# Graph network of four layers: three edge-sum layers run along 512 runs of edges instead of 128

**Trace summary.** How to read it: one execution, slowest core, us unless ns; L and a number is a source line. 1 busy time by engine, 2 the same in 40 slices (tenths; PEclk the granted TensorE clock), 3 DMA queues, 4 the chain that set the end, 5 groups by cost and what they waited for, 6 DMA issues and landing times.

```text
span 9042.1 us, 97603 instructions
## 1 busy us (share of the span) xinstructions
PE 2036.7 (23%) x13394; PEld 1902.1 (21%) x13395; DVE 5709.2 (63%) x12101; ACT 3157.2 (35%) x10870; POOL 6750.4 (75%) x6606
## 2 busy tenths in 40 slices
PE   0000000006666666666664000000003000000003
PEld 0000000004566666666664000000002000000002
DVE  6666656556677777777777555555556555555555
ACT  1111111113677777777775222222221111111111
POOL 6777777774788888888886777777775777777775
PEclk6555555557555555555555555555555555555555
DMA  5232222233777777777775222222222222222222
GB/s 125 80 81 80 81 77 81 82 82 118 215 220 220 219 222 222 222 220 222 222 223 158 65 67 65 65 66 66 65 65 52 65 65 65 66 66 65 65 66 56
DMA packets 914483, 1046.83 MB, mean 116 GB/s; under 512 B 156552, under 2 KB 696165, under 8 KB 911238
## 3 DMA queue, kind: packets, MB, share of 16 engines
q0 software_dynamic: 291200, 549.54, 25.0%
q1 hardware_dynamic: 623237, 496.78, 17.4%
HBM read 692.47 MB, written 354.78 MB: 116 GB/s over the span
## 4 chain that ended last, share of the span: by engine, by line
POOL 69%; issue 27%; DVE 1%; POOLq 1%; PE 1%; DMA 1%; ACT 0%; ACTq 0%; SPq 0%; DVEq 0%
POOL lanes L644 48%; POOL arena L644 19%; POOL lanes L634 1%; POOLq L664 1%; POOL arena L624 0%; POOLq L660 0%; PE ps L1456 0%; DVE arena L1212 0%; POOL arena L612 0%; DVE arena L1208 0%; PE ps L1509 0%; PE ps L1504 0%; DMA lanes<-table,idx 0%; DMA x<-in_x 0%; POOLq L679 0%
## 5 line engine op out<-in xcount | busy, mean ns | idle before, releaser
L644 POOL DMA_INDIRECT lanes<-table,idx x4689 | 4452.9, 950 | 1535.6 <-issue 1428.0
L1124 DVE TENSOR_SCALAR ps<-arena,scal 128x96 f32<-128x96 f32 (+1 forms) x4689 | 1511.5, 322 | 1760.0 <-ACT ps L783 817.4
L644 POOL DMA_INDIRECT arena<-table,idx x1664 | 2074.8, 1247 | 515.9 <-issue 509.7
L720 ACT COPY idx<-src_rows 128x4 int32 (+1 forms) x1173 | 224.7, 193 | 4665.4 <-DMA lanes<-table,idx 4660.1
L1127 DVE SCALAR_TENSOR_TENSOR arena<-arena,scal,ps 128x128 f32<-128x128 f32 (+1 forms) x4689 | 1641.2, 350 | 165.9 <-DVE ps L1124 0.3
L1431 PE MATMUL ps<-tT,next_onehot 128*128 128x512 f32 (+1 forms) x42 | 23.8, 733 | 5969.8 <-DVE tT L1190 5969.8
L1431 PEld LDWEIGHTS ps<-tT,next_onehot 128*128 128x128 f32 x42 | 10.4, 255 | 5983.3 <-DVE tT L1190 3961.6
L1422 PE MATMUL ps<-lanes 128*128 128x32 f32 x3328 | 791.4, 402 | 890.4 <-DVE lanes L1326 890.4
L1555 PE MATMUL ps<-t,arena 128*128 x3328 | 955.5, 402 | 0.0
L1422 PEld LDWEIGHTS ps<-lanes 128*128 128x128 f32 x3328 | 750.1, 330 | 917.6 <-issue 917.6
L1555 PEld LDWEIGHTS ps<-t,arena 128*128 128x128 f32 x3328 | 858.8, 318 | 0.0
(11 more groups left out here) (224 smaller groups left out, 3541.8 us busy)
## 6 DMA issues: line engine op xcount, KB each, us to landing
running_sums<-arena SPq DMA_DIRECT2D x780, 256.0 KB
arena<-step_rows SPq DMA_DIRECT2D x416, 256.0 KB, 4.3
running_sums<-arena SPq DMA_DIRECT2D x390, 272.0 KB
lanes<-table,idx POOLq DMA_INDIRECT x4689, 2.4
arena<-table,idx POOLq DMA_INDIRECT x1664, 4.4
table<-arena SPq DMA_DIRECT2D x24, 1088.0 KB
lanes<-in_edge_attr SPq DMA_DIRECT2D x368, 64.0 KB
table<-h SPq DMA_DIRECT2D x18, 256.0 KB, 2.4
```

The lines of the kernel that those rows point to most:

```text
L644: pool.indirect_dma_start(out=into, out_offset=None, in_=tableD[l], in_offset=bass.IndirectOffsetOnAxis(ap=index, axis=0)).then_inc(there, 16)
L720: nc.scalar.copy(idx[:, k % RING, :], idxS[:, bass.ds(i * ROUND + k * HB, HB)]).then_inc(wide_idx_ready, 1)
L1124: ts(terms[:, w:KEEP * w], prev[:, 0:(KEEP - 1) * w], scal[:, k, 1, u:u + 1], None, ALU.mult).then_inc(link, 1)
```

**Starting point.**

- time before, median of 3 runs: 9035.57 us (9028.76 to 9039.58)
- profiled execution: 9043.96 us, span 9042.1 us
- PE busy: 2036.7 us (23%)
- VectorE (DVE) busy: 5709.2 us (63%)
- ScalarE (ACT) busy: 3157.2 us (35%)
- GpSimd (POOL) busy: 6750.4 us (75%)
- chain that ended last, by engine: POOL 69%, issue 27%, DVE 1%, PE 1%, DMA 1%

**Task.**

```python
edge_index = jnp.stack([src, dst])
h = jnp.maximum(_layernorm(x, axis=-1), 0.0)
x = x + _L0_gnn_ref(h, edge_attr_32, src, dst, W0, b0, eps0)   # segment_sum(relu(h[src] + edge_attr), dst), then linear
h = jnp.maximum(_layernorm(x, axis=-1), 0.0)
x = x + _L1_gnn_ref(h, ..., src, dst, edge_type_86)            # relational attention layer; the diff leaves it as it is
h = jnp.maximum(_layernorm(x, axis=-1), 0.0)
x = x + _L2_gnn_ref(h, edge_index, edge_weight, W2, b2)        # segment_sum(edge_weight * h[src], dst), then linear, relu
h = jnp.maximum(_layernorm(x, axis=-1), 0.0)
x = x + _L3_gnn_ref(h, src, dst, W3, b3)                       # segment_sum(h[src], dst), then linear
```

**Change tried.** A partition now holds four runs of 391 edges (`SUB = 4`, `STEPS = 391`, 512 runs in all). A step is one edge of each of the 512 runs, so it covers four tiles: the gathers stay at 128 rows each, while a VectorE instruction of the chain works on four running sums per partition, 512 or 544 elements wide. The step has three VectorE instructions in place of two per tile: the running sums are multiplied by a mask into `held`, a second multiplication by the opposite mask moves the older sums one place on, into PSUM beside the new terms, and the two are added. The masks are made by VectorE in PSUM. Layer 2's edge weights are multiplied by VectorE (`weigh`) and no longer by ScalarE. Index copies, attribute loads, writes of the running sums and the waits of GpSimd go by groups of four steps (16 tiles); the ring holds four groups instead of eight lots, and the running sums two groups. With 512 runs there are four times as many ends to add: `run_ends` works for each of the four runs, `toadd` is made bank by bank in two buffers, and `place_ends` does four accumulating matmuls per bank.

```diff
-T4 = WIDE_LOTS * HB
-RING = 8
...
+SUB = 4
+STEPS = -(-N_EDGES // (P * SUB))
...
+UB = 4
+NG = -(-STEPS // UB)
+PAD = NG * UB
+LAST_LOTS = STEPS - (NG - 1) * UB
+TILE16 = SUB * 16
+RING = 4
+ROUNDS, REST = NG // RING, NG % RING
 TURN = {0: 0, 2: 1, 3: 2}
 WIDTH = {0: D + 2, 2: D, 3: D}
...
         ringA, fours = {}, {}
         for l in (0, 2, 3):
-            ringA[l], G1 = in_arena(0, (ROUND, KEEP * WIDTH[0]), "p (h u f) -> p h u f", h=RING, u=HB)
-            ringA[l] = ringA[l][:, :, :, 0:KEEP * WIDTH[l]]
+            ringA[l], G1 = in_arena(0, (2, SUB, UB, KEEP * WIDTH[0]), "p (g s u f) -> p g s u f", g=2, s=SUB, u=UB)
+            if l:
+                ringA[l] = arena[:, 0:2 * SUB * UB * KEEP * D].rearrange("p (g s u f) -> p g s u f", g=2, s=SUB, u=UB)
             fours[l] = arena[:, G1:G1 + QB * KEEP * WIDTH[l]].rearrange("p (B f) -> p B f", B=QB)
...
+        held, G4 = in_arena(G3, (SUB, KEEP * WIDTH[0]), "p (s f) -> p s f", s=SUB)
...
-        toadd = tT[:, :].rearrange("p (B f) -> p B f", B=QB)
+        toadd = []
+        for n in range(2):
+            v, G12 = in_arena(G12, (SUB, 4 * 4 * D), "p (s B f) -> p s B f", s=SUB, B=4)
+            toadd.append(v)
...
+        masks = ps[:, 4 * BANK:4 * BANK + 2 * 2 * SUB * UB].rearrange("p (g a s u) -> p g a s u", g=2, a=2, s=SUB)
...
             def put_sums(l, i, k):
 
-                w, nt = KEEP * WIDTH[l], tiles_of(i, k)
-                sp.wait_ge(link, link_count(l, i, k, nt))
-                sp.dma_start(sumsD[l].rearrange("(p t) f -> p t f", p=P)[:, bass.ds(i * ROUND + k * HB, nt), :],
-                             ringA[l][:, k, 0:nt]).then_inc(ring_moved[k], 16)
+                n = lots_of(i, k)
+                sp.wait_ge(link[UB - 1], link_count(l, i, k, 3))
+                sp.dma_start(sumsD[l].rearrange("(p s t) f -> p s t f", s=SUB, t=STEPS)
+                             [:, :, bass.ds(i * (RING * UB) + k * UB, n), :].rearrange("p s t f -> p s (t f)"),
+                             ringA[l][:, k % 2, :, 0:n].rearrange("p s u f -> p s (u f)")).then_inc(sums_out[k % 2], 16)
...
-                def wide(i, lots):
-
-                    for k in range(lots):
-                        n = pool.to_reg(lot_count(l, i, k))
+                def wide(i, groups):
+
+                    for k in range(groups):
+                        n = pool.to_reg(group_count(l, i, k))
                         pool.wait_ge(written[0], written[1])
                         pool.wait_ge(wide_idx_ready, n)
 
-                        pool.wait_ge(total_ready if l == 0 else filled, n)
-                        for u in range(tiles_of(i, k)):
-                            gather(grow[:, k, u, :], idx[:, k, u:u + 1], wide_gathered[k])
+                        pool.wait_ge(total_ready if l == 0 else filled[UB - 1], n)
+                        for u in range(lots_of(i, k)):
+                            for run in range(SUB):
+                                gather(grow[:, k, run, u, :], idx[:, k, run, u:u + 1], wide_gathered[k])
...
-            def fill(l, i, k, ahead):
+            def terms(l, i, k, ahead):
 
                 act.wait_ge(wide_gathered[k], gathered_count(l, i, k))
                 if ahead:
-                    wide_lot(i, k + RING)
-                act.wait_ge(link, link_count(l, i, k - 1, 0))
-                m = same[:, bass.ds(i * ROUND + k * HB, HB)]
-                nc.scalar.copy(scal[:, k, 0, :], m)
-                nc.scalar.activation(scal[:, k, 1, :], m, ACT.Relu, scale=-1.0, bias=ones[:, 0:1])
-                to = new(l, k)
-                if l == 0:
-                    nc.scalar.copy(to[:, :, :, D:D + 2], fresh2[:, bass.ds(i * (ROUND // 2) + k * (HB // 2), HB // 2)])
-                    act.wait_ge(total_ready, i * RING + (k + 1 + RING))
-                    nc.scalar.activation(to[:, :, :, 0:D], total[:, k % LOTS].rearrange("p (b j) f -> p b j f", b=2), ACT.Relu
-                                         ).then_inc(filled, 1)
-                elif l == 2:
-                    for u in range(HB):
-                        last = nc.scalar.activation(to[:, u // 2, u % 2, 0:D], grow[:, k, u], ACT.Copy,
-                                                    scale=wgt[:, bass.ds(i * ROUND + (k * HB + u), 1)])
-                    last.then_inc(filled, 1)
-                else:
-                    nc.scalar.copy(to[:, :, :, 0:D], grow[:, k].rearrange("p (b j) f -> p b j f", b=2)).then_inc(filled, 1)
-
-            def lots(l):
+                    wide_rows(i, k + RING)
+                if l < 3:
+                    act.wait_ge(total_ready, i * RING + (TURN[l] * NG + k + 1 + RING))
+                of = attr if l == 0 else grow
+                for u in range(UB):
+                    act.wait_ge(link[(u + 2) % UB], link_count(l, i, k, 3 if u >= 2 else 0))
+                    to = new(l, u)
+                    if l == 0:
+                        nc.scalar.copy(to[:, :, :, D:D + 2], by_pairs(fresh[:, :, bass.ds(i * (RING * UB) + (k * UB + u), 1), :]
+                                                                     .rearrange("p s t a -> p s (t a)")))
+                    nc.scalar.activation(to[:, :, :, 0:D], by_pairs(of[:, k, :, u]), ACT.Relu if l == 0 else ACT.Copy
+                                         ).then_inc(filled[u], 1)
+
...
-            def chain(l, i, k):
-
-                w = WIDTH[l]
-                dve.wait_ge(filled, i * RING + (BEFORE[l] + k + 1 + RING))
-                if l:
-                    dve.wait_ge(ring_moved[k], written_count(l, i, k))
-                for u in range(tiles_of(i, k)):
-                    prev = ringA[l][:, k, u - 1] if u else ringA[l][:, (k - 1) % RING, HB - 1]
-                    terms = new(l, k)[:, u // 2, u % 2]
-                    dve.wait_ge(link, link_count(l, i, k, u))
-                    ts(terms[:, w:KEEP * w], prev[:, 0:(KEEP - 1) * w], scal[:, k, 1, u:u + 1], None, ALU.mult
-                       ).then_inc(link, 1)
-                    dve.wait_ge(link, link_count(l, i, k, u) + 1)
...
+            def mask(i, k):
+
+                of = same[:, :, bass.ds(i * (RING * UB) + k * UB, UB)]
+                cp(masks[:, k % 2, 0], of)
+                return ts(masks[:, k % 2, 1], of, -1.0, 1.0, ALU.mult, ALU.add)
+
+            def per_run(l, k, a, u, places):
+
+                return masks[:, k % 2, a, :, u:u + 1].rearrange("p (b j) a -> p b j a", b=2).to_broadcast(
+                    [P, 2, 2, places * WIDTH[l]])
+
+            def chain(l, i, k, ahead):
+
+                w, now = WIDTH[l], ringA[l][:, k % 2]
+                last_one, both, this_one = (number(link_count(l, i, k, n)) for n in (0, 2, 3))
+                there = number(group_count(l, i, k) + RING)
+                written = number(written_count(l, i, k))
+                hold = by_pairs(held[:, :, 0:KEEP * w])
+                for u in range(UB):
+                    prev = now[:, :, u - 1] if u else ringA[l][:, 1 - k % 2, :, UB - 1]
+                    new_ = new(l, u)
+                    if u:
+                        dve.wait_ge(link[u - 1], this_one)
+                    else:
+                        dve.wait_ge(link[UB - 1], last_one)
+                    tt(hold, by_pairs(prev), per_run(l, k, 0, u, KEEP), ALU.mult).then_inc(link[u], 1)
+                    dve.wait_ge(filled[u], there)
+                    tt(new_[:, :, :, w:KEEP * w], by_pairs(prev[:, :, 0:(KEEP - 1) * w]), per_run(l, k, 1, u, KEEP - 1), ALU.mult
+                       ).then_inc(link[u], 1)
+                    if u == 0:
+                        dve.wait_ge(sums_out[k % 2], written)
+                    dve.wait_ge(link[u], both)
+                    tt(by_pairs(now[:, :, u]), hold, new_, ALU.add).then_inc(link[u], 1)
+                    if u == 1 and ahead:
+                        ahead()
+
+            def add(i, k, twice):
+
+                dve.wait_ge(wide_gathered[k % RING], gathered_count(0, i, k))
+                dve.wait_ge(attr_loaded[k % RING], attr_count(i, k, twice))
+                at = attr[:, k % RING]
+                tt(at, grow[:, k % RING], at, ALU.add).then_inc(total_ready, 1)
+
+            def weigh(i, k):
+
+                dve.wait_ge(wide_gathered[k % RING], gathered_count(2, i, k))
+                at = grow[:, k % RING]
+                tt(at, at, wgt[:, :, bass.ds(i * (RING * UB) + k * UB, UB)].unsqueeze(3).to_broadcast([P, SUB, UB, D]),
+                   ALU.mult).then_inc(total_ready, 1)
...
+            def groups(l, i, n, prepare):
+
+                for k in range(n):
+                    def ahead(k=k):
+                        if not last_group(i, k):
+                            if prepare:
+                                prepare(i, k + 1)
+                            mask(i, k + 1)
+                    chain(l, i, k, ahead)
...
 
-                final = ringA[l][:, (WIDE_LOTS - 1) % RING, LAST_LOT - 1].rearrange("p (r f) -> p r f", r=KEEP)
...
```

(127 more changed lines are left out.)

324 lines of the change are left out of this document (163 added, 161 removed).

**Outcome.** The edit cost 1.2% of the run time.

The kernel after takes 9142.02 us (median of 6 runs, 9136.66 to 9155.67), the kernel before 9038.84 us beside it: a ratio of 1.0118, with a 95% interval of 1.0105 to 1.0131. It is slower by 103 us.

What follows compares the result with a forecast made beforehand. The prediction took GpSimd's gathers to bound layers 0, 2 and 3, with the added cost at the uncovered layer ends: 9036 + 78 (ends) + 2 (start) - 10 (gathers) = 9106 us, range 9065 to 9150.

Steps and rivals of the forecast that it cites:

- the ends: Ends of layers 0, 2 and 3: first pick about 22 us later plus 4 us, so 26 us a layer, 78 in all.
- the gathers: GpSimd's gathers: at most about 33 us of excess beside VectorE, of which fewer layer 0 additions may return some 10.
- GpSimd sets the pace: Layers 0, 2 and 3: 4,689 gathers fill about 5,880 us and are kept, so shorter VectorE work lies off the path.
- The path: Layer ends: two buffers tie VectorE to TensorE; the first pick starts only after all seven banks, some 33 us after the chain.
- the 4 us forecast: Each layer's end: last three steps of three 0.69 us instructions each and a last write of 12 tiles, estimated +4 us.
- the whole delay stays: Layer ends: picks follow one another on VectorE, so the first pick's delay of about 22 us remains.
- The start: Start of the kernel: costs perhaps 2 us more.

**Why the prediction was right, and where it was off.**

The forecast was slower, 9106 us with a range of 9065 to 9150; the time is 9142 us. The direction and the main cause were right. That the size came out within the range is in part luck: the ends cost 14 us less than forecast and the gathers 40 us more.

**The main cause.** The 103 us come first from the work on the ends of the runs. Four times as many runs end in each layer, and their ends are worked off after the last gather, when only the fetching of the running sums goes on beside it. Two kernels that differ only in this, with the work for all four runs and for one run of each partition, took 9113.0 and 9058.4 us: 54.6 us, and the three layer ends in their traces differ by 54.4 us. Second, GpSimd's gathers wait for the additions and the weighing of layers 0 and 2, which are now one instruction of 0.70 us instead of short ones or none: split in four, with the same elements, the time fell from 9142.0 to 9113.0 us. With these instructions split and the ends worked off for one run only, 15 us remain over the kernel before.

**That GpSimd sets the pace and the saved VectorE work is worth nothing** was right. VectorE is busy 807 us less, and the gathers of layer 3 take 1951.2 us against 1949.8 (one gather more is 1.25 us). When 714 us of VectorE work were put back, layer 3's gathers took 1951.3 us.

**The ends** were forecast at 26 us a layer, 78 in all, and the first pick indeed starts 25.2, 26.3 and 23.1 us later after the last gather than before. The path was the one named: two buffers tie VectorE to TensorE, and the pick stands behind the last bank. Two sizes inside were off and made up for each other, which is luck. The first one: the first pick follows the chain's end in layer 3 by 29.7 us and not 33, since four matmuls took 3.4 us a bank and not 4.8. The forecast divided a row of before, 8.54 us for seven matmuls, that mixes two levels of TensorE's clock. After an idle time of 1,974 us (1,984 us after the change) TensorE ran its first 5.4 us at a granted clock of 0.50 (1.2 GHz), with 0.85 us from one weight load to the next, and then at 1.00 (2.4 GHz), with 0.43 us (us, busy times, then PEclk, in two stretches of before and two of after):

```profile
8961.80:8967.20 5.40, 5.34 (x7) 2.22 (x8) 0.00 (x0) 0.00 (x0) 4.18 (x5) 0.50 0.20 46
8968.00:8971.00 3.00, 2.39 (x8) 1.01 (x6) 2.96 (x5) 0.00 (x0) 2.39 (x3) 1.00 0.23 60
...
9043.50:9049.00 5.50, 5.43 (x7) 2.33 (x8) 2.22 (x2) 0.00 (x0) 4.58 (x4) 0.50 0.14 36
9050.00:9064.00 14.00, 14.00 (x34) 6.22 (x33) 9.36 (x5) 0.00 (x0) 11.56 (x9) 1.00 0.12 33
```

Of the 28 matmuls after the change all but the first three or four ran at the higher level. The second one: the chain itself ended later, by 4.8 us in layer 3, near the 4 us forecast, but by 8.8 in layer 2 and 7.0 in layer 0. There VectorE prepares the next group in the middle of a group, so the last but one group stands half done until the last rows land, as the end of layer 2 shows (timeline of after):

```profile
6946.45 0.94 POOL L693 DMA_INDIRECT lanes<-table,idx  x1 [0.30 <-issue]
6948.84 0.69 DVE L1220 TENSOR_TENSOR lanes<-lanes,wgt 128x512 f32<-128x512 f32 x1 [6.38 <-DMA lanes<-table,idx]
...
6960.45 0.69 DVE L1205 TENSOR_TENSOR arena<-arena,ps 128x512 f32<-128x512 f32 x1
```

Six steps of about 1.9 us lie behind the weighing, two of the group before and four of the last. What the forecast took for certain, that the whole delay stays, did not hold: 3 to 5 us a layer came back after the first pick, and the ends grew by 63.6 us in all, not 78. The start cost 0.7 us, not 2.

**The gathers** are the step that failed. The forecast gave them 10 us back, since layer 0 would have fewer additions (98 instead of 391); they took 30 us more, 3.7 us of it for the three gathers more. It counted instructions and left their length out. A gather that starts while an instruction with two SBUF inputs has just begun waits for most of the rest of it: an addition of 0.29 us cost the gather up to 0.12 us, one of 0.70 us 0.39 to 0.52 us. Over the whole of layer 0, counting gathers lengthened by 0.03 us or more, the additions cost 7.1 us before and 25.6 us after. So 10 us were not to be had from the additions even if all had gone: most of what layer 0's gathers lost before, 16.0 us, went to 25 comparisons of 1.03 us, which the change keeps (28 of them cost 16.4 us after). One of them in the timeline of before:

```profile
721.47 1.03 DVE L1148 TENSOR_SCALAR tT<-arena,thr 128x1562 f32<-128x1562 f32 x1
...
721.76 1.56 POOL L644 DMA_INDIRECT lanes<-table,idx  x1 [0.31 <-issue]
```

**Open.** The 54.6 us of the ends, the 29.0 us of the split and the 15.2 us left add up to 98.8 of the 103 us; the kernel before itself took 4.4 us more beside the edited kernels than beside the kernel after. Some 6 us of what the split saved in the gathers belong to the comparisons of layer 0, which it moved (16.4 to 10.0 us); why they met the gathers at other moments was not tried. In the sum of the stages 91.7 us are placed; the profiled execution was one of the faster ones of after, and the other 11 us of the medians' difference are not placed. Why cutting the ends, or adding to the chain, moved the additions' start by the 0.1 us that decides whether they meet a gather was not tried.

**What to carry to other kernels.**

Before shortening an engine's work, read which engine never waits: here GpSimd issued a gather every 1.25 us before and after, and 807 us less of VectorE bought nothing. More parallel runs mean more ends to join, and that joining lies where no other work covers it, so price the serial part first (here 18 us a layer between the chain's end and the first pick). On an engine that is off the path, one long instruction with two SBUF inputs can cost the GpSimd queue more than several short ones; splitting it in four took 27 us out of the gathers here.

**What the runs showed of the hardware.**

- Whether a gather is delayed, and for how long, depends on tenths of a microsecond. In 750 us of layer 0 of the kernel after, 20 of 37 additions started 0.05 to 0.18 us before a gather, and each of these lengthened it by 0.39 to 0.52 us; those that started nearer to the gather's start, or after it, did not. Wait and lead add up to about 0.56 us for the instruction of 0.70 us, and to about 0.17 us for the one of 0.29 us. In the other kernels additions of 0.70 us led a gather by up to 0.28 us, and the longest lead still cost 0.28 us.
- A long instruction with one tensor input from SBUF can do it too. In layer 0 of the kernel before, all 25 comparisons (128x1562 in fp32, 1.03 us or a little more) started 0.16 to 0.62 us ahead of a gather, which then took 1.30 to 1.69 us. The chain instructions, of 0.56 to 0.69 us with one input in PSUM, left layer 3's gathers at 0.944 us.
- That additions meet gathers so often has a reason in the timing: rows land about 2.4 us after their gather's start (the last of layer 2 started at 6946.45 and its weighing at 6948.84), which is nearly two gather periods of 1.25 us, so the instruction that waits for them starts close to the start of a gather. A second execution of the same program repeated the gathers' times within about 1 us.
